# A graph network kernel: edge fields and clears on VectorE, active edges packed by pairs of chunks

### What is the reference?

```python
h = relu(layernorm(x))
x = x + gcn_conv(gcn_conv(h, W1, b1), W2, b2)        # segment sums of z[src] * norm over dst
h = relu(layernorm(x))
C = 0.5 * (cos(edge_weight * pi / 5.0) + 1.0)
C = C * (edge_weight < 5.0)                           # most edges get a zero here
W = (silu(edge_attr @ mlp_w1 + mlp_b1) @ mlp_w2 + mlp_b2) * C[:, None]
agg = segment_sum((h @ lin1_w)[src] * W, dst) / max(count(dst), 1)
x = x + silu(agg @ lin2_w + lin2_b) @ lin_w + lin_b
```

### Which lines change?

- `edge_fields` and `clear` move from ScalarE's list to VectorE's. The fields are copied behind the pack one-hots of the slot; the clears stand at the end of the slot as before, now as a memset.
- Two neighbouring chunks now share one range of 96 columns. The rank of an edge in the second chunk of a pair counts on from the first (a second product with `ones_b` in the head adds the first chunk's actives), the one-hots are 96 wide, and the two products of a pair accumulate in PSUM. ScalarE copies two ranges of 96 per group instead of four of 64.
- The test for the fast path checks that no pair has more than 96 active edges.
- One code one-hot buffer fewer (7 for 8).

```diff
+PACK_WINDOW = 96
+PACK_PAIRS = 2
-CODE_SETS = 8
+CODE_SETS = 7
...
-    WIDE = SUPER + WINDOW
+    WIDE = SUPER + PACK_WINDOW
...
-        pack_onehot = sb("pack_onehot", [P, 2, CHUNKS, WINDOW])
+        pack_onehot = sb("pack_onehot", [P, 2, CHUNKS, PACK_WINDOW])
...
             def pack_out(q):
...
-                for k in range(CHUNKS):
-                    wait(act, packed_out, q * CHUNKS + k)
-                    nc.scalar.copy(packed_T[:, run % 2, bass.ds(at[k], WINDOW)],
-                                   ps_pack[0:RF, k * WINDOW:(k + 1) * WINDOW]).then_inc(packed_out, 1)
+                for pair in range(PACK_PAIRS):
+                    wait(act, packed_out, q * PACK_PAIRS + pair)
+                    nc.scalar.copy(packed_T[:, run % 2, bass.ds(at[2 * pair], PACK_WINDOW)],
+                                   ps_pack[0:RF, pair * PACK_WINDOW:(pair + 1) * PACK_WINDOW]).then_inc(packed_out, 1)
...
-            def edge_fields(q):
-                wait(act, packed, q - EDGE_SLOTS + 1)
-                nc.scalar.copy(edge_in[:, q % EDGE_SLOTS, :, R:RF],
-                               fields[:, :, q * CHUNKS:(q + 1) * CHUNKS].rearrange("p f k -> p k f")
-                               ).then_inc(attr_fields, 1)
...
             def pack_select(q):
                 wait(dve, packed, q - 1)
-                make_onehot(pack_onehot[:, q % 2, :, :], rank[:, q, :], iota_b).then_inc(pack_ready, 1)
+                vec.tensor_tensor(pack_onehot[:, q % 2, :, :], lo_iota[:, 0:PACK_WINDOW, :].rearrange("p w k -> p k w"),
+                                  rank[:, q, :].unsqueeze(2).to_broadcast([P, CHUNKS, PACK_WINDOW]), ALU.is_equal
+                                  ).then_inc(pack_ready, 1)
+
+            def edge_fields(q):
+                wait(dve, packed, q - EDGE_SLOTS + 1)
+                vec.tensor_copy(edge_in[:, q % EDGE_SLOTS, :, R:RF],
+                                fields[:, :, q * CHUNKS:(q + 1) * CHUNKS].rearrange("p f k -> p k f")
+                                ).then_inc(attr_fields, 1)
...
-                nc.scalar.copy(adjacency[:, b, :, CLEAR:COLS],
-                               zeros[:, 0:COLS - CLEAR].unsqueeze(1).to_broadcast([P, HIGH, COLS - CLEAR])
-                               ).then_inc(cleared, 1)
+                vec.memset(adjacency[:, b, :, CLEAR:COLS], 0.0).then_inc(cleared, 1)
...
                         for q in following[0:1]:
                             pack_select(q)
+                        for q in following:
+                            edge_fields(q)
                         for chunk in fresh[0:2]:
                             chunk_matrices(*chunk)
...
+                        if n in plan.clears:
+                            clear(plan.clears[n])
...
             for lo, hi, ps in ((0, 512, ps_count[:, 0, :]), (512, NC, ps_count[:, 1, 0:NC - 512])):
-                last = mm(ps, triangle[:], active[:, lo:hi], start=True, stop=True)
+                mm(ps, triangle[:], active[:, lo:hi], start=True, stop=False)
+                last = mm(ps.rearrange("p (c t) -> p c t", t=2)[:, :, 1], ones_b[:],
+                          active[:, lo:hi].rearrange("p (c t) -> p c t", t=2)[:, :, 0], start=False, stop=True)
...
             def pack(q):
...
-                wait(pe, packed_out, CHUNKS * q)
+                wait(pe, packed_out, PACK_PAIRS * q)
                 wait(pe, packed_read, q // SUPER_GROUPS)
                 for k in range(CHUNKS):
-                    last = mm(ps_pack[0:RF, k * WINDOW:(k + 1) * WINDOW], edge_in[:, s, k, :],
-                              pack_onehot[:, q % 2, k, :], start=True, stop=True)
+                    pair = k // PACK_PAIRS
+                    last = mm(ps_pack[0:RF, pair * PACK_WINDOW:(pair + 1) * PACK_WINDOW], edge_in[:, s, k, :],
+                              pack_onehot[:, q % 2, k, :], start=(k % 2 == 0), stop=(k % 2 == 1))
```

More of the change, by code:

```diff
@@ L410, in gnn_kernel @@
         triangle = sb("triangle", [P, P], BF16)
-        ones_b = sb("ones_b", [P, 2], BF16)
+        ones_b = sb("ones_b", [P, P], BF16)
         ones = sb("ones", [P, P])
@@ L795, in store_packed @@
             def store_packed(run):
-                sp.wait_ge(packed_out, CHUNKS * SUPER_GROUPS * (run + 1))
+                sp.wait_ge(packed_out, PACK_PAIRS * SUPER_GROUPS * (run + 1))
                 sp.dma_start(packed_attr[:, run * SUPER:(run + 1) * SUPER],
@@ L1039, in _ @@
             over(sum_row[:, 0:full - 5], sum_row[:, 6:full + 1], -P)
-            count_over(total_row, WINDOW)
+            pair_totals = total_row.rearrange("a (c t) -> a c t", t=2)
+            both = like(test_row, pair_totals[:, :, 0:1])
+            link(gps.tensor_tensor(both, pair_totals[:, :, 0:1], pair_totals[:, :, 1:2], ALU.add))
+            count_over(both, PACK_WINDOW)
             run_first = sum_row[:, 0:NC].rearrange("a (r c) -> a r c", c=SUPER_CHUNKS)
@@ L1276, in fast_path @@
                 act.wait_ge(table_stored, 16 * PARTS)
-                clear(0)
                 for c in (1, 2):
@@ L1282, in fast_path @@
                     for n in range(SLOT_COUNT[c]):
[L1283 to L1287, removed]
                         packs = plan.packs.get(n, [])
@@ L1315, in fast_path @@
                             zero_packed(n - PARTS)
-                        if n in plan.clears:
-                            clear(plan.clears[n])
                 if update_at(PLAN[2], SLOT_COUNT[2] - 1) is not None:
@@ L1604, in chunk_matrices, with clear @@
                                   ALU.is_equal).then_inc(chunk_onehot, 1)
+            def clear(number):
+                b = buffer_of(1 if number <= len(KEPT) else 2, BUILT[number])
+                if number > len(KEPT):
+                    dve.wait_ge(part_used[2], PARTS * (PLAN[2].tiles.index(BUILT[number - 1]) + 1))
+                elif number >= 2:
+                    dve.wait_ge(part_used[1], PARTS * (number - 1))
+                    dve.wait_ge(tile_kept[b], 16 * PARTS * (number // 2))
+                vec.memset(adjacency[:, b, :, CLEAR:COLS], 0.0).then_inc(cleared, 1)
             def split_rest(b):
@@ L1739, in fast_path @@
             def fast_path():
+                clear(0)
                 window_onehot(1, 0)
@@ L2071, in pack @@
                 pe.wait_ge(pack_ready, q + 1)
-                wait(pe, packed_out, CHUNKS * q)
+                wait(pe, packed_out, PACK_PAIRS * q)
                 wait(pe, packed_read, q // SUPER_GROUPS)
                 for k in range(CHUNKS):
-                    last = mm(ps_pack[0:RF, k * WINDOW:(k + 1) * WINDOW], edge_in[:, s, k, :],
-                              pack_onehot[:, q % 2, k, :], start=True, stop=True)
+                    pair = k // PACK_PAIRS
+                    last = mm(ps_pack[0:RF, pair * PACK_WINDOW:(pair + 1) * PACK_WINDOW], edge_in[:, s, k, :],
+                              pack_onehot[:, q % 2, k, :], start=(k % 2 == 0), stop=(k % 2 == 1))
                 last.then_inc(packed, 1)
             def turn_packed(run):
-                pe.wait_ge(packed_out, CHUNKS * SUPER_GROUPS * (run + 1))
+                pe.wait_ge(packed_out, PACK_PAIRS * SUPER_GROUPS * (run + 1))
                 tile = packed_T[R:RF, run % 2, 0:SUPER].rearrange("p (t e) -> p t e", e=P)
```

### Where does the old version spend its time?

The page is one execution under the profiler, slowest core; times in us unless marked ns, Lnnn a source line. Parts: engine busy times, 40 slices in busy tenths (PEclk is TensorE's granted clock), DMA queues, the critical chain, the costliest instruction groups (busy, mean ns, idle before and its releaser), DMA issues.

```text
span 1820.8 us, 37401 instructions
## 1 busy us (share of the span) xinstructions
PE 1359.4 (75%) x12468; PEld 1130.3 (62%) x12468; DVE 857.6 (47%) x3023; ACT 707.1 (39%) x1907; POOL 1006.5 (55%) x1038
## 2 busy tenths in 40 slices
PE   3356777787777777777548888888888477888877
PEld 1235666666666656666447877778877355666555
DVE  4954435455544544464313435535543524454445
ACT  3646655556655555556303423323310101111111
POOL 7576454545544544555356565655665466555553
PEclk9956989988888897898569999999999568778887
DMA  3244445546445454455646767766756523334332
GB/s 108 79 137 137 139 132 147 146 148 168 148 145 157 143 150 124 128 150 157 184 152 175 206 185 199 195 183 191 214 160 165 129 59 93 77 83 96 94 73 57
DMA packets 260345, 255.34 MB, mean 140 GB/s; under 512 B 136211, under 2 KB 217800, under 8 KB 259253
## 3 DMA queue, kind: packets, MB, share of 16 engines
q1 hardware_dynamic: 217269, 165.00, 31.6%
q0 software_dynamic: 42880, 87.88, 18.3%
HBM read 182.45 MB, written 70.31 MB: 139 GB/s over the span
## 4 chain that ended last, share of the span: by engine, by line
PE 50%; another core or an unknown queue 14%; issue 11%; ACT 10%; DVE 8%; ACTq 3%; DMA 2%; SPq 1%; DVEq 1%; POOL 1%
PE ps_product L2101 19%; PE ps_banks L2058 9%; PE ps_pack L2075 6%; ACT adjacency L1212 5%; ACT packed_T L1254 3%; PE ps_banks L2145 3%; PE ps_banks L2040 2%; PE ps_banks L2244 2%; ACTq L1248 2%; PE ps_product L2236 2%; PE ps_banks L2255 2%; PE ps_pack L2236 1%; DMA src_raw<-in_src_dram 1%; PE ps_banks L2137 1%
## 5 line engine op out<-in xcount | busy, mean ns | idle before, releaser
L2101 PE MATMUL ps_product<-adjacency,table_parts 128*128 128x232 bf16 x4704 | 569.8, 275 | 16.7 <-issue 12.1
L1050 POOL DMA_INDIRECT ring_parts<-node_table_parts,src_idx x384 | 374.8, 976 | 359.3 <-PE ps_banks L2040 219.8
L1050 POOL DMA_INDIRECT ring_parts<-node_table,src_idx x384 | 373.8, 973 | 260.4 <-issue 108.1
L2101 PEld LDWEIGHTS ps_product<-adjacency,table_parts 128*128 128x128 bf16 x4704 | 474.9, 103 | 43.9 <-issue 18.4
L1212 ACT CAST adjacency<-ps_banks 128x550 f32 x504 | 336.4, 668 | 394.9 <-PE ps_banks L2058 167.8
L2058 PE MATMUL ps_banks<-code_onehot,lo_onehot 128*128 128x400 bf16 (+2 forms) x1494 | 252.4, 282 | 105.1 <-ACT adjacency L1212 59.2
L1050 POOL DMA_INDIRECT ring_parts<-node_table,packed_src x216 | 204.8, 948 | 157.0 <-issue 65.5
L1254 ACT COPY packed_T<-ps_pack 67x64 f32 x832 | 173.3, 208 | 287.6 <-PE ps_pack L2075 139.0
L2058 PEld LDWEIGHTS ps_banks<-code_onehot,lo_onehot 128*128 128x128 bf16 x1494 | 154.7, 120 | 169.4 <-issue 110.5
L2075 PE MATMUL ps_pack<-pack_onehot,edge_in 128*67 128x64 f32 x1664 | 161.7, 245 | 111.9 <-ACT edge_in L1240 47.5
L2075 PEld LDWEIGHTS ps_pack<-pack_onehot,edge_in 128*67 128x67 f32 x1664 | 140.4, 158 | 128.0 <-issue 126.7
(11 more groups left out here) (280 smaller groups left out, 1434.8 us busy)
## 6 DMA issues: line engine op xcount, KB each, us to landing
kept_tiles<-adjacency SPq DMA_DIRECT2D x98, 406.0 KB
adjacency<-kept_tiles SPq DMA_DIRECT2D x98, 406.0 KB
edge_in<-in_edge_attr_dram SPq DMA_DIRECT2D x207, 128.0 KB
packed_attr<-packed_T SPq DMA_DIRECT2D x8, 864.0 KB
adjacency<-packed_attr SPq DMA_DIRECT2D x6, 1152.0 KB
ring_parts<-node_table,src_idx POOLq DMA_INDIRECT x384
ring_parts<-node_table_parts,src_idx POOLq DMA_INDIRECT x384
node_table_parts<-table_parts SPq DMA_DIRECT2D x7, 672.0 KB
```

The costliest lines, as they stand in the source:

```text
L1050: gps.indirect_dma_start(to, None, rows, bass.IndirectOffsetOnAxis(index, 0)).then_inc(gathered[s], 16)
L2101: product = mm(ps_product[:, 0:COLS], table_parts[:, k, part, :], adjacency[:, buffer_of(c, tile), k, :], start=(k == 0 and part == 0), st ...
```

### How fast was the old version?

| what | value |
|---|---|
| time, median of 3 runs | 1822.22 us (1817.6 to 1829.27) |
| the profiled execution | 1822.56 us, span 1820.8 us |
| busy over the span | TensorE 75%, VectorE 47%, ScalarE 39%, GpSimd 55% |
| first pass, about 150 to 900 us | TensorE 560.66, ScalarE 429.91, VectorE 362.62 us busy |
| pack one-hot on VectorE, 128x256 | 208 times, mean 421 ns |
| clear of a tile's end on ScalarE, 128x2400 | 18 times, 2191 ns |
| copy of a counted chunk on ScalarE | 504 times, mean 668 ns |

### What did the forecast say?

In the first pass TensorE leads but often waits for ScalarE; in the second TensorE is busy 126.16 of 150 us. 1822 - 55 + 35 = 1802 us, less 10 for the handover 1792 us, 8 in 10 between 1755 and 1828.

### Did it help?

Change in run time: -3.0%.

The changed kernel took 1768.35 us (median, 1767.16 to 1777.2) against 1823.97 us for the kernel before in the same comparison: ratio 0.970, 95% interval 0.9678 to 0.9723, so 3.0% or about 55 us faster. The profiled execution of it took 1758.89 us, 9.5 us less than the median, with a span of 1757.1 us; that of the kernel before took 1822.56 us, near its median.

The account below looks back on a forecast made before the run.

Parts of the forecast that it names:

- 40 for TensorE's waits: First pass, before the pack products: half of 81.3 us of TensorE waits on `edge_in` and `packed_T` copies won, 40 us.
- 15 around the adjacency copies: TensorE's waits around the adjacency copies get shorter, 15 us more won.
- 10 for the handover: Pairs shorten the handover between two packs of one slot: 10 us more, taken off after the sum.
- 30 for wider products: TensorE's 32 more columns per product record: 20 us charged in the first pass, 10 us in the second.
- 5 for a code buffer fewer: Seven code buffers for eight: 5 us charged.
- about 30 us of ScalarE time: Clears taken from ScalarE: about 30 us of its time, beside 105 us from copies in the first pass.
- 44 us was said: TensorE's 1664 product records, each 32 columns wider: 27 ns a record, 44 us in all.
- VectorE's load: VectorE takes wider one-hots, fields and clears: 80 to 110 us over a pass pair, in which it is about half busy.
- feared delay of the code one-hots: Longer VectorE queue delays code one-hots the count products need; TensorE pays all 44 us, for 1840 us.

### Why was the prediction right, and which of its terms were wrong?

The forecast was 1792 us, 1755 to 1828, and faster with chance 0.60. The kernel took 1768.35 us, in the range and on the forecast side, with nearly twice the forecast gain (55 against 30 us). The prediction had credited 65 us (40 for TensorE's waits, 15 around the adjacency copies, 10 for the handover) and charged 35 (30 for wider products, 5 for a code buffer fewer). That the credits lie near the measured gain is in part luck: some of them were for the fields and the clears, which bring nothing, and the copies brought more than was put on them. The charges were not felt.

**The main cause is the number of copies out of the pack bank.** For each group ScalarE now makes two copies of 96 columns for four of 64, 0.58 us for 1.16 us. With the pairs kept and each copy split in two again, so that a group's copies take 1.13 us, the ratio to the kernel before rises from 0.970 to 0.9913: about 70% of the gain is gone. Reading the traces for the stations of a group gives, in mean us over the first 135 of the 140 groups of the first pass, one profile each (rows 1 and 2 are the two profiles of the result, rows 3 to 6 ran on one chip and rows 7 to 9 on another):

```
kernel                          products  products' end   copies  copies' end       sum
                                          to first copy           to next products
before                            0.78        1.67         1.18       1.84          5.47
changed                           0.93        1.58         0.58       1.93          5.03
fields and clears moved only      0.76        1.64         1.18       1.88          5.46
packing by pairs only             0.91        1.68         0.59       2.01          5.20
changed, fields back              0.94        1.63         0.59       2.02          5.19
changed, copies of 48 columns     0.96        1.49         1.14       1.84          5.44
changed, second profile           0.97        1.63         0.58       2.04          5.22
changed, four idle copies ahead   0.99        2.32         0.58       1.73          5.63
changed, four behind              0.95        1.69         0.58       2.18          5.40
```

The stations form a ring, because there is one pack bank: TensorE can't write the next group before ScalarE has read this one. In the kernel before, 70 of 135 such products started within 0.35 us of the end of the copies, so in about half of the rounds TensorE took the bank as soon as it was free. The sum is the length of the pass over its groups, whatever the cause; what the table adds is where it changed. The change takes 0.59 us out of the ring's copies and puts 0.15 us into its products, 0.44 us less; times 140 groups that is 62 us, and in the pair of profiles of the result the pass became 59.4 us shorter, with the two stations between unchanged (3.51 us both). The other kernels packed by pairs with two copies and no idle ones have 0.15 to 0.18 us more in these two stations. They ran on chips on which the kernel before took 1846 us and not 1824 us, and it was not profiled there; the sizes of the effects are therefore taken from the times, as ratios. By the Trainium skill, page "PSUM — Partial Sum Buffer", section "PSUM bank collisions raise a hardware error", two engines may not touch one bank in the same partitions at once, disjoint columns included; no run here shows it, and a second pack bank wasn't tried, since all eight are taken.

**Copy time costs in two ways.** Four idle copies per group (0.93 us) ahead of the real ones made the changed kernel 62.6 us slower, four behind them 33.2 us. So 29 us is the later release of the bank, and 33 us comes with ScalarE's time at either of the two places. The profiles agree: against the changed kernel on the same chip a round of the ring is 0.41 and 0.18 us longer, 57 and 25 us over the pass. How the 33 us come about is not shown: the count products' wait on ScalarE's chunk copies, the natural place for them, was 60.2 us in the changed kernel and 60.0 us with the four behind. Over 140 groups (130 us) the four ahead cost 0.48 us for each us. The copies split again add 0.55 us a group, 77 us: 37 us by this rate, and 2.1% of 1846 us is 39 us measured.

**The waits on the fields: wrong in what ended them, near in size.** The prediction counted half of 81.3 us of TensorE waits before the pack products as won, 46.9 us of them ended by the fields' copy. These waits did fall to 48.9 us, but not for the fields. With fields and clears alone moved to VectorE the kernel took 1848.67 us against 1846.01 (ratio 1.0015), and between 150 and 860 us the wait on the copies was 67.5 us, where fields and copies together had made 67.7 us in the kernel before. The wait was for several things, and the row named the last to come. The prediction's "15 us more from shorter waits around the adjacency copies" was near enough in the row (52.1 to 42.6 us), but the clears, to which about 30 us of ScalarE time was put, bring nothing either: with fields and clears both left on ScalarE the packing by pairs alone had ratio 0.9705. Whether their removal gives ScalarE something that VectorE's 62 us of added work takes away wasn't separated; only the net is shown.

**The handover was mis-sized.** The shorter handover from one pack of a slot to the next was put at 10 us, as an extra behind the sum. With the waits on the copies it was the main term: 39 us go with the number of copies alone.

**The charge for wider products, 30 us: the work is there, the cost is not.** TensorE's records did grow, by 34.8 us in sum (161.7 to 196.5) where 44 us was said, and by 20.6 us in the first pass, where 20 us was charged. But in the same pass its other products took 26.1 us less at a higher granted clock, and the second pass, where 10 us was charged, became 3.7 us shorter. With four copies per group in both, the kernel with the wide products (ratio 0.9913) was even faster than the one with narrow products and the same moves (1.0015). Why is open: they differ also in one-hots, accumulation by pairs, code buffers and 12 ns for each copy (48 columns for 64). The granted clock differs too, as cause or as consequence: over the whole execution it was 0.869 to 0.880 in all nine executions with the wide products and 0.846 to 0.865 in all eleven with the narrow ones.

**VectorE's load: size about right, the feared effect absent.** The estimate was 80 to 110 us; the pack one-hots gained 27 us (421 to 553 ns each), the fields took 37 us and the clears 19 us, 83 us together, while VectorE's busy time rose by 61.9 us (857.6 to 919.5). The feared delay of the code one-hots didn't come: TensorE's wait on them fell from 10.9 to 4.4 us. VectorE had time to spare, for it waits on TensorE. In the first pass of the kernel before it stood at the pack one-hots until a pack buffer was free, and at the code one-hots until a code buffer was:

```profile
DVE pack_onehot L1578 <- PE ps_pack L2075: 199.1, 61, 7.3
DVE code_onehot L1603 <- PE ps_banks L2058: 32.8, 28, 4.2
```

and in that of the changed one:

```profile
DVE code_onehot L1590 <- PE ps_banks L2062: 92.5, 74, 3.6
DVE pack_onehot L1564 <- PE ps_pack L2080: 56.4, 30, 3.8
```

Part of the wait only moved, from the pack buffers to the code buffers, of which there is one fewer. VectorE's idle time in the pass fell by 103.7 us (392.6 to 288.9), of which 59 us is the shorter pass and 45 us its added work. In the same rows the kernel with eight code buffers and only the moves has 32.3 us at the code one-hots, and the profiles with seven have 86.8 us and more (150 to 860 us); whether it is the buffer wasn't tested by itself. The 5 us charged for the buffer don't show in TensorE's wait.

### What carries over to other kernels?

When a buffer has one copy and goes around several in-order engines, add up its ring (write, wait, read out, wait) and compare with the stage's time per round; of the time added to a station of the ring about half was lost here (0.48 us for each us), of the same time behind the ring's release about a quarter, and moving other work from ScalarE to VectorE brought nothing. Wider products need not cost what they add to the busy time of an engine that waits in between. A wait's releaser is only the last to come: before counting such a row as a gain, ask what else the waiting instruction needs and when that is ready. Copies out of PSUM of 48 to 96 columns cost mostly a fixed time here (about 157 of 196 to 235 ns), so fewer and wider ones paid even though the products that feed them got wider.

### What did the runs show of the hardware?

- A ScalarE copy from PSUM took 196, 208 and 235 ns for 48, 64 and 96 columns: by these three, 0.81 ns per column beside about 157 ns that don't depend on them.
- TensorE's granted clock fell after a wait. In the kernel before, these products, after 3.69 us of waiting,

```profile
518.79 1.14 PE L2075 MATMUL ps_pack<-pack_onehot,edge_in 128*67 128x64 f32 x8 [3.69 <-ACT packed_T L1254]
...
525.17 0.65 PE L2075 MATMUL ps_pack<-pack_onehot,edge_in 128*67 128x64 f32 x8
```

took 1.14 us where the same eight records took 0.65 us soon after. The granted clock was 0.50 (1.2 GHz) from 518.7 to 520 us and 1.00 (2.4 GHz) from 525 to 526 us. Over the first pass it rose with the change from 0.86 to 0.91, and the products other than the pack products took 26.1 us less for the same number of records. So part of the gain came back through the clock; no run holds the clock fixed to say how much.
- VectorE cleared a tile's end in 1058 ns where ScalarE took 2191 ns. Its record counts 1200 four-byte elements for 2400 two-byte ones.
